# Moving the attention weight loads from ScalarE's stream to SyncE's in a fused transformer layer

## The edit

The waits and the issues of the three attention weight loads are recorded in SyncE's stream where they stood in ScalarE's. What is loaded, into which slot, after which event and at which place of the program stays as it is. The same two lines change in all three functions:

```diff
                 def load_wqk(rr, u=u):
                     si = (u * 4 + rr) % 2
                     slot = si * 8192
                     if u * 4 + rr >= 2:
-                        P.wait("scalar", tc, M[("qkv_mm_done", u * 4 + rr - 2)])
+                        P.wait("sync", tc, M[("qkv_mm_done", u * 4 + rr - 2)])
                     else:
-                        P.wait("scalar", dstc, M[("scrq", 3)])
-                    P.op("scalar", lambda sy, rr=rr, slot=slot: sy.dma_start(
+                        P.wait("sync", dstc, M[("scrq", 3)])
+                    P.op("sync", lambda sy, rr=rr, slot=slot: sy.dma_start(
                         out=qkvo[:, slot:slot + 4096], in_=scr_q[rr][:, 0:4096]),
                         dq[si], 16)
...
                 def load_wv(rr, u=u):
...
-                        P.wait("scalar", tc, M[("vmm", u * 4 + rr - 2)])
+                        P.wait("sync", tc, M[("vmm", u * 4 + rr - 2)])
...
-                    P.op("scalar", lambda sy, rr=rr, slot=slot: sy.dma_start(
+                    P.op("sync", lambda sy, rr=rr, slot=slot: sy.dma_start(
                         out=qkvo[:, slot + 4096:slot + 6144], in_=scr_q[rr][:, 4096:6144]),
                         dq[si], 16)
...
                 def load_wo_part(rr, u=u):
...
-                        P.wait("scalar", tc, M[("wo_mm_done", u * 4 + rr - 2)])
+                        P.wait("sync", tc, M[("wo_mm_done", u * 4 + rr - 2)])
...
-                    P.op("scalar", lambda sy, rr=rr, slot=slot: sy.dma_start(
+                    P.op("sync", lambda sy, rr=rr, slot=slot: sy.dma_start(
                         out=qkvo[:, slot + 6144:slot + 8192], in_=scr_q[rr][:, 6144:8192]),
                         dq[si], 16)
```

## The program it belongs to

```python
def layer(x):
    x = x + layernorm(attn(layernorm(x)))
    x = x + layernorm(ffn(layernorm(x)))
    return x

def attn(x):                       # 16 heads of 64, segments of 512, dilation 4
    Q, K, V = x @ Wq + bq, x @ Wk + bk, x @ Wv + bv
    # head h takes the tokens of its segment at offset h % 4: 128 of 512
    scores = einsum('bnshd,bnshd->bnsh', Qs, Ks) * 64 ** -0.5
    probs = softmax(scores, axis=2)           # over the 128 tokens
    out = zeros; out[those tokens, head h] = probs[..., None] * Vs
    return out @ Wo + bo

def ffn(x):                        # hidden width 3072, weights int32 / 127
    h = silu(x @ w_gate.T) * (x @ w_up.T)
    return h @ w_down.T
```

## Where the time went without the edit

| | before |
|---|---|
| time, median of 2 runs | 3873.73 us (3857.64 to 3889.82) |
| the profiled execution's time | 3858.27 us |
| its span on the slowest core (core 3) | 3856.7 us |
| PE busy | 2689.5 us, 70% |
| DVE busy | 1101.8 us, 29% |
| ACT busy | 763.0 us, 20% |
| chain that ended last: PE, DMA, DVE, ACT | 59%, 14%, 12%, 7% |
| of it, loads of `qkvo` from `scr_q` | 4% |
| granted PE clock, 862 to 952 us (attention) | 0.66 |
| granted PE clock, 952 to 1120 us (gate and up) | 0.98 |

### One profiled run, no edit

One profiled execution on the slowest core, in us unless ns is written; L12 is line 12 of the kernel. 1 busy time (PEld: TensorE's weight loads), 2 busy tenths in 40 slices (PEclk: granted clock), 3 DMA queues, 4 the chain that ended last, 5 costly groups with the idle time before them and its releaser, 6 DMA issues.

```text
span 3856.7 us, 37034 instructions; the slowest of 8 cores (3820.7 to 3856.7 us)
## 1 busy us (share of the span) xinstructions
PE 2689.5 (70%) x12867; PEld 1272.3 (33%) x12867; DVE 1101.8 (29%) x1972; ACT 763.0 (20%) x1441; POOL 459.1 (12%) x373
## 2 busy tenths in 40 slices
PE   0123589835995579945996569945996569945996
PEld 0122334322442334322443234322442234422442
DVE  1112421234114331234113331234213331234213
ACT  0000321123111221123111221123111231123111
POOL 2110100121002100112002100112002110122002
PEclk9999789966998689966998689976998689976998
DMA  7887124540446224550445224550445314550444
GB/s 147 200 152 157 63 93 158 159 152 17 148 139 201 69 74 151 165 161 22 137 141 183 102 66 153 151 182 22 137 139 176 111 56 153 146 197 22 132 142 136
DMA packets 252438, 493.25 MB, mean 128 GB/s; under 512 B 48952, under 2 KB 61264, under 8 KB 247648
## 3 DMA queue, kind: packets, MB, share of 16 engines
q1 hardware_dynamic: 198080, 329.33, 27.6%
q0 software_dynamic: 40352, 94.43, 10.3%
q10 hardware_dynamic: 13824, 67.12, 5.3%
HBM read 457.23 MB, written 60.82 MB: 134 GB/s over the span
## 4 chain that ended last, share of the span: by engine, by line
PE 59%; DMA 14%; DVE 12%; ACT 7%; issue 5%; POOL 2%; ACTq 0%; DVEq 0%; POOLq 0%; SPq 0%
PE pg L699 17%; PE pu L705 17%; PE pd L764 16%; DMA qkvo<-scr_q 4%; DMA ring_d<-scr_d 3%; ACT xh_tm L215 3%; DMA xhB<-wg 2%; PE pq L402 2%; PE pkv L402 2%; PE ptr L224 2%; DMA xhB<-wu 2%; POOL x_tm L456 1%; PE pao L615 1%; DVE y_sb L777 1%; DMA scr_d<-h_sb 1%
## 5 line engine op out<-in xcount | busy, mean ns | idle before, releaser
L699 PE MATMUL pg<-xhB,ring_g 128*128 128x512 bf16 x3072 | 752.8, 389 | 0.0
L764 PE MATMUL pd<-ring_d,h_sb 128*128 128x512 bf16 x3072 | 690.8, 386 | 69.2 <-DMA ring_d<-scr_d 31.7
L705 PE MATMUL pu<-xhB,ring_u 128*128 128x512 bf16 x3072 | 728.3, 380 | 0.0
L720 DVE TENSOR_TENSOR h_sb<-silu_sb,pu 128x512 bf16<-128x512 f32 x384 | 264.1, 688 | 1081.3 <-ACT silu_sb L715 1081.3
L764 PEld LDWEIGHTS pd<-ring_d,h_sb 128*128 128x128 bf16 x3072 | 299.7, 99 | 460.3 <-issue 124.4
L715 ACT ACTIVATE silu_sb<-pg 128x512 f32<-128x512 f32 x384 | 229.3, 597 | 1118.0 <-PE pu L705 1117.9
L699 PEld LDWEIGHTS pg<-xhB,ring_g 128*128 128x128 bf16 x3072 | 306.7, 100 | 377.3 <-issue 32.8
L705 PEld LDWEIGHTS pu<-xhB,ring_u 128*128 128x128 bf16 x3072 | 302.0, 98 | 368.3 <-issue 10.3
L224 PE MATMUL ptr<-identb,xh_tm 128*128 128x128 bf16 x1024 | 106.6, 268 | 447.5 <-ACT xh_tm L215 443.6
L821 POOL TENSOR_TENSOR ostg<-t_sb,x_tm 128x1024 f32<-128x1024 f32 x64 | 150.1, 2345 | 2117.9 <-ACT t_sb L813 2088.7
L215 ACT ACTIVATE xh_tm<-x_tm,stats 128x1024 bf16<-128x1024 f32 x128 | 151.3, 1231 | 489.7 <-PE pkv L402 357.2
(11 more groups left out here) (79 smaller groups left out, 1453.9 us busy)
## 6 DMA issues: line engine op xcount, KB each, us to landing
ring_g<-scr_g SPq DMA_DIRECT2D x384, 256.0 KB, 2.6
ring_u<-scr_u SPq DMA_DIRECT2D x384, 256.0 KB, 3.0
ring_d<-scr_d SPq DMA_DIRECT2D x384, 256.0 KB, 2.8
x_tm<-x POOLq DMA_DIRECT2D x64, 512.0 KB, 9.1
qkvo<-scr_q ACTq DMA_DIRECT2D x32, 1024.0 KB, 6.9
qkvo<-scr_q ACTq DMA_DIRECT2D x64, 512.0 KB, 7.8
out<-ostg POOLq DMA_DIRECT2D x64, 512.0 KB, 6.2
scr_q<-qkvo SPq DMA_DIRECT2D x4, 2048.0 KB, 8.5
```

Of the source, the lines that this page charges most:

```text
L699: P.op("tensor", lambda t, slot=slot, gsl=gsl, nt=nt, kcc=kcc, pg=pg: t.matmul(pg[:, 512 * gsl:512 * gsl + 512], ring_g[:, D * slot + 128 ...
L705: P.op("tensor", lambda t, slot=slot, gsl=gsl, nt=nt, kcc=kcc, pu=pu: t.matmul(pu[:, 512 * gsl:512 * gsl + 512], ring_u[:, D * slot + 128 ...
L720: P.op("vector", lambda v, gsl=gsl, ssl=ssl, hc=hc, nt=nt, pu=pu: v.tensor_mul(h_sb[:, D * hc + 512 * nt:D * hc + 512 * nt + 512], silu_sb ...
L764: P.op("tensor", lambda t, ji=ji, j=j, hf=hf, kcc=kcc, slot=slot, pd=pd: t.matmul(pd[ji][:, 512 * hf:512 * hf + 512], h_sb[:, D * kcc + 12 ...
```

## Expected

The prediction took the bound to be a chain through ScalarE's in-order stream, not matmul throughput. Its terms, 99 + 24 - 6 = 117 us off about 3865, gave 3748 us, range 3705 to 3800.

## Timing with the edit

The edit saved 2.9% of the run time.

The kernel took 3759.15 us (median of 11 runs), against 3880.49 us (median of 10) before. The ratio of after to before is 0.971, with a 95% interval of 0.9677 to 0.9743, so about 112 us of 3865 are gone. The profiled execution took 3762.49 us. Forecast were 3748 us.

The account below looks back on a forecast made before the run.

Parts of the forecast that it names:

- The second cause: Unit boundaries: tiles 2 and 3 normalized under the Q and K matmuls, 1.8 us, plus about 0.7 for two later issues off ScalarE.
- that makes 14.2 us at each of seven boundaries, 99 us: Unit boundaries: 11.7 us from an earlier first Q matmul, plus 1.8 and about 0.7, at each of seven.
- 11.7 forecast for the first Q matmul: Second unit's start: the first Q matmul moves from 814.15 to about 802.4, no longer waiting for weight loads.
- The forecast 3 us: Round 2: Q matmul starts about 5 us sooner, but softmax holds ScalarE, so 3 us counted, eight times: 24 us.
- The startup term: First unit: its loads come behind the startup stores in SyncE's stream, an estimated 6 us lost once.
- the two large terms: Gains of 99 us at the seven unit boundaries and 24 us in round 2 of eight units.
- The strongest way to the other side: Boundaries: earlier loads slow output stores and x loads, layer-norm chain comes 18 us later, gain gone, about 3880 us.

## Review

### Why the prediction was right, and which terms were off

**The main cause is when the first two rounds' weight loads of a unit are issued.** Before, they stood in ScalarE's stream behind the last layer norms of the unit before, and the first matmul of the attention waited for them. In the second unit they were issued 19.6 us after the last down matmul ended (796.9 against 770.62 + 6.64 = 777.3), as the timeline of the kernel before shows:

```profile
770.62 6.64 PE L764 MATMUL pd<-ring_d,h_sb 128*128 128x512 bf16 x30
...
796.86 0.33 ACTq L370 DMA_DIRECT2D qkvo<-scr_q  x1
```

After the change they went out 6.5 us ahead of its end (766.7 against 773.2). Issued then, they kept TensorE waiting no longer: the stretch from the last down matmul to the first Q matmul fell from 34.0 to 24.9 us at each of seven boundaries, 63 us. With these six loads alone moved to SyncE the ratio was 0.9817, 63% of the gain; with them issued early by ScalarE itself the stretch was just as short (24.90 us); with the whole change in place, but these loads held until the old moment, it was 33.2 us again and the ratio 0.9886. Neither the engine nor its queue is the reason. The Trainium skill says in "DMA: Bandwidth & Descriptors", section "Issuing engines are not separate DMA queues", that transfers issued from different engines run on the same 16 DMA engines. The equal 24.9 us from either engine agree with it.

**The second cause was named too: ScalarE no longer stands behind load waits.** The next load's wait stood ahead of normalizing tiles 2 and 3; with only the six loads within the rounds moved to SyncE, the stretch from the first Q to the first V matmul fell from 19.50 to 17.04 us and the ratio was 0.9899. The forecast counted 1.8 + 0.7 = 2.5 us at a boundary; measured are 2.52 + 0.36 = 2.9.

**The boundary was mis-sized by taking one for seven.** The step "that makes 14.2 us at each of seven boundaries, 99 us" rested on the second unit of one core, where the first Q matmul waited 10.06 us for its weights. That boundary behaved nearly as forecast: 814.15 - 777.27 = 36.9 us before, 798.59 - 773.15 = 25.4 us after, 11.4 gained against 11.7 forecast for the first Q matmul (the two profiles show different cores). But over seven boundaries and eight cores the wait of that matmul for the loads averaged 7.15 us before; after, it waited 1.07 us, for the normalized tile. A boundary gave 11.93 us with what follows in round 0, 84 in all instead of 99.

**The rounds gave 2.0 us a unit, not 3.** A unit's attention has four rounds, 0 to 3. About 5 us were forecast for an earlier start of round 2's Q matmul, 3 of them kept; measured from round 1's, it starts 4.1 us sooner. The forecast 3 us are there when round 1 ends: 1.34 us up to its softmax and 1.92 more up to its probability broadcast, 3.26 together. Then 2.16 us are lost in round 2's output projection, where the granted clock fell from 0.96 to 0.55, and 0.94 come back behind it. With the last round load alone held back by 4.4 us, as it came before, the mean matmul there took 462 ns instead of 609 (405 before) and the rounds gave 0.67 us more; the rest of that loss is not explained. Eight units make 16 us instead of 24.

**The startup term had the wrong sign.** "6 us lost once" counted only that the first unit's loads come late behind the stores of the startup. That happened: from the first transposes to the first Q matmul it took 12.7 to 13.4 us in the three kernels with these loads on SyncE, 6.7 to 7.2 us in the four that left them on ScalarE. But the transposes themselves began at 358.9 to 361.7 us with them on SyncE and at 368.7 to 373.8 us with them on ScalarE. On ScalarE they are issued at about 130 us, in the middle of the weight preparation; that their 4 MB slow its transfers is a reading of these seven traces, not tried by itself. The first Q matmul started at 372.3 to 374.7 us against 375.8 to 381.1: some 3 us gained, where the cores of one kernel lie 12 to 17 us apart.

**The sum.** By the two profiles, averaged over the cores: 84 at the boundaries, 16 in the rounds, 6 in this pair's startup, 5 in gate and up, less 10 in the down stretches, is 101 us; the runs, which go by the slowest core, say 112, and no stretch accounts for the 11 between. The 1.3 us that a down stretch takes longer after the change (93.20 to 94.51) are mostly clock and not waiting: its granted clock averaged 0.964 instead of 0.976 and its 384 matmuls 388.1 ns instead of 385.0, while TensorE stood idle for 9.1 us instead of 8.9. Why the clock was lower is open. That 117 us were forecast and 112 measured is in part luck: the two large terms were 23 us too high together (123 against 84 + 16), and the startup, counted as a loss of 6, was no loss.

**The strongest way to the other side did not come.** It was that earlier weight loads slow the output stores and x loads; these landed in 4.7 and 8.0 us instead of 6.2 and 9.1, and the layer-norm chain at the boundary kept its pace.

### What to carry to other kernels

A load in a compute engine's in-order stream costs twice: it goes out only when the engine gets there, and its wait holds up compute recorded behind it that needs nothing of the load. Look for a matmul that waits on a DMA whose buffer had long been free, and give the load to a stream that is idle at that moment, behind the last transfer that is still urgent. Before multiplying a wait by the number of its occurrences, average it over them.

### What the runs showed of the hardware

A load that lands earlier can slow later matmuls. In the second unit of the kernel after, where the last weight load of the attention's four rounds came early, TensorE stood 3.08 us before the output projection of round 2, and the granted clock over it was 0.50 (1.2 GHz); in the kernel before, where that load came late, the pause was 0.55 us and the clock 1.00 (2.4 GHz), so that a pair of 128x512 matmuls took 0.60 instead of 1.03 us. Holding that load back by 4.4 us, and with it the prefetches behind it in SyncE's stream, brought the mean matmul there from 609 to 462 ns. That the pause is what lowers the clock is not shown: with the load held, 26 of 56 units ran these matmuls at a mean above 450 ns without any pause in front. The Trainium skill says in "TensorE: Matmul & The Clock Gate", section "What's actually happening", that K, the clock pulses of every 8 that its activity gate lets through, is 4 or 8 and never between; the clock records of the kernels before and after agree, all of them 0.50 or 1.00, and the means of 0.55 and 0.96 are mixtures of the two.

Issuing has a price on ScalarE: the six loads in a row at a boundary kept it from its next activation for 2.49 us, and a transfer issued from ScalarE beside SyncE's last down load delayed that load (6.47 us to land instead of 3.40) enough for TensorE to wait 1.52 us per unit boundary.
